# Graph and expert layers: where the rows of the feed-forward part are made ready, and its weights split

**Trace summary.** How to read it: one execution, slowest core, us unless ns; L and a number is a source line. 1 busy time by engine, 2 the same in 40 slices (tenths; PEclk the granted TensorE clock), 3 DMA queues, 4 the chain that set the end, 5 groups by cost and what they waited for, 6 DMA issues and landing times. The chain is left out here.

```text
span 1919.9 us, 37038 instructions
## 1 busy us (share of the span) xinstructions
PE 1695.6 (88%) x13554; PEld 1465.3 (76%) x13554; DVE 1475.2 (77%) x2843; ACT 1106.2 (58%) x2019; POOL 146.6 (8%) x129
## 2 busy tenths in 40 slices
PE   0554899999999999999955999999999999999998
PEld 0433678777777777777834999888888888888887
DVE  4967999999999999999988676555555555555554
ACT  5645755555555555555412777666666666666664
POOL 4675000000000000000031000000000000000000
PEclk9775699999999999999975999999999999999999
DMA  7553636363535454544543000000000000000000
GB/s 206 162 168 111 135 80 139 78 139 82 135 88 129 94 123 100 117 106 111 114 160 101 1 10 9 9 12 1 12 13 1 12 13 1 12 13 1 12 12 12
DMA packets 355283, 136.07 MB, mean 71 GB/s; under 512 B 313111, under 2 KB 351055, under 8 KB 355180
## 3 DMA queue, kind: packets, MB, share of 16 engines
q1 hardware_dynamic: 349580, 118.27, 25.1%
q0 software_dynamic: 5600, 16.44, 3.0%
HBM read 43.10 MB, written 12.92 MB: 29 GB/s over the span
## 5 line engine op out<-in xcount | busy, mean ns | idle before, releaser
L915 PE MATMUL psum<-vring,counts_t 128*128 128x258 f16 x4802 | 611.5, 276 | 72.4 <-DVE acc L1349 62.3
L915 PEld LDWEIGHTS psum<-vring,counts_t 128*128 128x128 bf16 x4802 | 440.1, 98 | 174.4 <-DVE acc L1349 104.1
L695 ACT ACTIVATE counts<-psum 128x392 bf16<-128x392 f32 x800 | 356.7, 495 | 357.0 <-PE psum L901 356.9
L1496 DVE TENSOR_TENSOR h_lo<-relu_out,h_hi 128x512 fp32r<-128x512 f32 (+1 forms) x416 | 273.9, 661 | 352.8 <-ACT h_hi L780 346.2
L778 ACT ACTIVATE relu_out<-psum,bn_cols 128x512 f32<-128x512 f32 (+1 forms) x416 | 315.1, 757 | 291.3 <-PE psum L992 283.6
L1349 DVE TENSOR_TENSOR acc<-acc,psum 128x774 f32<-128x774 f32 (+1 forms) x425 | 387.1, 912 | 15.2 <-PE psum L915 15.0
L780 ACT ACTIVATE h_hi<-psum,bn_cols 128x512 fp32r<-128x512 f32 (+1 forms) x416 | 312.7, 752 | 0.0
L1337 DVE TENSOR_TENSOR hot_lo<-wide_lo,iota_lo 128x1024 bf16<-128x1024 bf16 x400 | 261.7, 674 | 1.5 <-ACT wide_hi L702 1.5
L901 PE MATMUL psum<-hot_hi,hot_lo 128*128 128x98 bf16 x3200 | 220.9, 211 | 15.5 <-ACT counts L695 10.4
L901 PEld LDWEIGHTS psum<-hot_hi,hot_lo 128*128 128x128 bf16 x3200 | 190.3, 99 | 35.5 <-ACT counts L695 9.9
L1337 DVE TENSOR_TENSOR hot_hi<-wide_hi,iota_hi 128x800 bf16<-128x800 bf16 x400 | 214.9, 556 | 0.0
(11 more groups left out here) (166 smaller groups left out, 1589.3 us busy)
## 6 DMA issues: line engine op xcount, KB each, us to landing
values_scratch<-vs SPq DMA_DIRECT2D x7, 906.5 KB, 5.4
x_sb<-in_x_dram SPq DMA_DIRECT2D x7, 896.0 KB, 10.3
x_again<-in_x_dram SPq DMA_DIRECT2D x7, 896.0 KB, 5.2
vring<-values_scratch SPq DMA_DIRECT2D x24, 258.0 KB, 2.7
out_dram<-acc SPq DMA_DIRECT2D x10, 512.0 KB, 2.9
w_stage<-in_L_ffn_W_dram SPq DMA_DIRECT2D x4, 1024.0 KB, 11.6
w_stage<-in_L_ffn_Wo_dram SPq DMA_DIRECT2D x2, 1024.0 KB, 7.3
out_dram<-acc SPq DMA_DIRECT2D x3, 384.0 KB, 2.5
```

The costliest lines, as they stand in the source:

```text
L695: act.activation(counts[par][:, :, u * UC:(u + 1) * UC], src, ACT.Copy).then_inc(cnt_ps_free, 1)
L915: last = pe.matmul(psum[:, 2 + SUM_N * ((slot + par) % 2) + r, 0:VW], counts_t[par][tile][:, hi * P:(hi + 1) * P], vring[par][:, tile, hal ...
L1496: dve.tensor_tensor(h[1][:, m, 0:n * P], relu_out[l][m][:, 0:n * P], h[0][:, m, 0:n * P].bitcast(f32), ALU.subtract).then_inc(h_ready[l], 1)
```

**Old kernel.**

| what | value |
|---|---|
| time, median of 3 | 1923.73 us |
| profiled execution: time, span | 1921.55 us, 1919.9 us |
| TensorE busy | 1695.6 us (88%) |
| VectorE busy | 1475.2 us (77%) |
| ScalarE busy | 1106.2 us (58%) |
| GpSimd busy | 146.6 us (8%) |
| mean granted TensorE clock | 0.952 |
| first of three weight loads issued | 958.60 us from the span's start |
| one step (one expert) of a three-tile chunk on TensorE, in the chain of waits: L1006 at 1062.98, L992 at 1065.11, next L992 at 1068.42 | 2.13 + 2.08 + 2.19 us |

**Computes.**

```python
edge_index = jnp.stack([src, dst])                      # 200000 edges, sorted by dst
x = x + gnn(_layernorm(x), edge_index, ...)             # x is [6250, 256]; returns num / den by node
x = x + ffn(_layernorm(x)[None], ...)[0]

def gnn(x, edge_index, W1, b1, W2, b2):
    row, col = edge_index[0], edge_index[1]
    neigh = x[col]
    w = sigmoid(relu(neigh @ W1 + b1) @ W2 + b2)
    num = segment_sum(neigh * w, row, num_segments=6250)
    den = segment_sum(w, row, num_segments=6250)
    return where(den > 0, num / maximum(den, 1e-12), 0)

def ffn(x, Wr, br, W1, ..., W2, ..., Wo, bo):           # 8 experts, every layer 256 x 256
    w = softmax(mean(x, axis=0) @ Wr + br)
    h = relu(bn1(einsum('bfd,edh->bfeh', x, W1) + b1))
    h = relu(bn2(einsum('bfeh,ehk->bfek', h, W2) + b2))
    y = einsum('bfeh,ehd->bfed', h, Wo) + bo
    return einsum('bfed,fe->bfd', y, w)
```

**Patch.** The first residual, its statistics and the normalising of the first chunk stay among the last sums. The other six residuals leave this place: 42 tiles go in 11 lots of up to four, three lots in a chunk, after experts 2, 4 and 6 of chunks 0 to 3, each with its statistics; their input rows land in `xn2`. Deviations are taken after step (0, 7) for tiles 7 to 18 and after (3, 6) for the others. Weights are loaded by expert, three layers together, each straight into the place of its lo part, so there is no staging; experts 0 and 1 load once the transposes that read that place are done, then 2 and 3, then 4 and 5 after the last pair but one's sums, then 6 and 7 after all sums. GpSimd subtracts in place, by expert. TensorE waits in the first chunk for one more expert at each step, and the first chunk's routing transposes and bias products move into its first step.

```diff
 
 TERM_STEP = 32
 N_STACK = 2 * TERM_STEP + N_EXP
-N_PART = 2 * (LAYERS + 1)
-STAGES = 3
-
-LAST_ORDER = (("sum", 0), ("rows", 0), ("statistics", 0), ("sum", 1), ("sum", 2), ("rows", 1), ("normalise", 0), ("sum", 3),
-              ("sum", 4), ("rows", 2), ("sum", 5), ("sum", 6), ("rows", 3), ("rows", 4), ("split", 0), ("rows", 5),
-              ("shift", 0), ("rows", 6), ("weights", 0))
-
-NORM_AT = {(0, 4): 1, (0, 5): 2, (1, 2): 3, (1, 4): 4, (1, 6): 5, (2, 2): 6}
-NORM_END = {(0, 6): (1, 2), (2, 4): (3, 6)}
+X_FIRST = 7
+X_LOT = 4
+N_XLOT = -(-(NT - X_FIRST) // X_LOT)
+
+LAST_ORDER = (("sum", 0), ("rows", 0), ("statistics", 0), ("sum", 1), ("sum", 2), ("normalise", 0),
+              ("sum", 3), ("sum", 4), ("sum", 5), ("sum", 6))
+
+XLOT_AT = {(c, e): 3 * c + i for c in range(4) for i, e in enumerate((2, 4, 6)) if 3 * c + i < N_XLOT}
+DEV_AT = {(0, 7): (X_FIRST, X_FIRST + 3 * X_LOT), (3, 6): (X_FIRST + 3 * X_LOT, NT)}
 
 
 def program(nc, x, dst, edges, g_w1, g_b1, g_w2, g_b2, f_wr, f_br, f_w1, f_b1, f_g1, f_be1, f_m1, f_v1,
...
@@ -207,7 +207,7 @@
         lists.close()
         first_rows = ExitStack()
         sb(first_rows, "xn2_below", [P, CH, D], f32)
-        x_again = [sb(first_rows, f"x_again{i}", [P, HS, D], f32) for i in range(2)]
+        x_first = sb(first_rows, "x_first", [P, X_FIRST, D], f32)
         first_rows.close()
 
...
@@ -219,12 +219,14 @@
         w_parts = sb(ph3, "w_parts", [P, CH, N_STACK], f32r)
         sb(ph3, "lists_rest", [P, 2 * NPAIR * P + (P + 2 * NHI) * CG - 2 * (CH * D + (LAYERS * KC + 1 + KC) * CH * P + CH * N_STACK)], bf16)
         sb(ph3, "acc_kept", [P, NT, VW], f32)
-        w_split = [[sb(ph3, f"w{l}_{n}", [P, N_EXP, KC, D], f32r) for n in ("hi", "lo")] for l in range(LAYERS + 1)]
+        raw = ExitStack()
+        w_raw = []
+        for e in range(N_EXP):
+            sb(raw, f"w_raw_below{e}", [P, LAYERS + 1, KC, D], f32)
+            w_raw.append(sb(raw, f"w_raw{e}", [P, LAYERS + 1, KC, D], f32))
+        raw.close()
+        w_split = [[sb(ph3, f"w_{n}{e}", [P, LAYERS + 1, KC, D], f32r) for n in ("hi", "lo")] for e in range(N_EXP)]
         xt2, h1 = [None, None], [None, None]
-        stage = ExitStack()
-        sb(stage, "xt2_below", [P, 2 * KC, CH * P], f32)
-        w_stage = [sb(stage, f"w_stage{i}", [P, N_EXP // 2, KC, D], f32) for i in range(STAGES)]
-        stage.close()
         for i in range(2):
             xt2[i] = [sb(ph3, f"xt2_{n}{i}", [P, KC, CH * P], f32r) for n in ("hi", "lo")]
...
@@ -388,11 +391,9 @@
 
             return (SG - OWN_COARSE) * NSG + (SG - OWN_FINE) * (g + 1)
 
-        def weight_part(i):
-
-            l, half = divmod(i, 2)
-            e = slice(half * (N_EXP // 2), (half + 1) * (N_EXP // 2))
-            return (f_w1, f_w2, f_wo)[l][e], w_split[l][0][:, e, :, :], w_split[l][1][:, e, :, :]
+        def x_lot(i):
+            t0 = X_FIRST + i * X_LOT
+            return t0, min(X_LOT, NT - t0)
 
         def rounds(eng, body):
...
@@ -471,21 +472,28 @@
             rounds(sp, body)
 
 
-            def load_rows(s):
-                if s >= 2:
-                    sp.wait_ge(x_again_used, s - 1)
-                sp.dma_start(x_again[s % 2][:, :, :], x_tiles[:, s * HS:(s + 1) * HS, :]).then_inc(x_again_in[s % 2], 16)
-
-            def load_weights(i):
-                if i >= STAGES:
-                    sp.wait_ge(w_ready, i - STAGES + 1)
-                sp.dma_start(w_stage[i % STAGES][:, :, :, :],
-                             weight_part(i)[0].rearrange("e (k p) h -> p e k h", p=P)).then_inc(w_in[i % STAGES], 16)
+            def load_weights(e):
+                for l, w in enumerate((f_w1, f_w2, f_wo)):
+                    sp.dma_start(w_raw[e][:, l, :, :], w[e].rearrange("(k p) h -> p k h", p=P)).then_inc(w_in[e], 16)
+
+            def load_x_lot(i):
+                t0, n = x_lot(i)
+                sp.dma_start(xn2[:, 0:n, :], x_tiles[:, t0:t0 + n, :]).then_inc(x_lot_in, 16)
+
             sp.wait_ge(cnt_ps_free, NPAIR * NU + 2)
-            for load, i in ((load_rows, 0), (load_rows, 1), (load_weights, 0), (load_weights, 1), (load_weights, 2),
-                            (load_rows, 2), (load_weights, 3), (load_rows, 3), (load_weights, 4), (load_rows, 4),
-                            (load_weights, 5), (load_rows, 5), (load_rows, 6)):
-                load(i)
+            sp.dma_start(x_first[:, :, :], x_tiles[:, 0:X_FIRST, :]).then_inc(x_first_in, 16)
+            sp.wait_ge(turned[1], 16 * (NPAIR - 1))
+            load_weights(0)
+            load_weights(1)
+            sp.wait_ge(turned[0], 16 * (NPAIR - 1) + 16 * (NT - 2 * (NPAIR - 1)))
+            load_weights(2)
+            load_weights(3)
+            sp.wait_ge(sum_ps, (NPAIR - 1) * SPR)
+            load_weights(4)
+            load_weights(5)
+            sp.wait_ge(sum_ps, NPAIR * SPR)
+            load_weights(6)
+            load_weights(7)
 
             out_tiles = out.rearrange("(t p) d -> p t d", p=P)
 
@@ -494,6 +502,12 @@
                     c, par, n, t0 = prev
                     sp.wait_ge(rows_ready, c + 1)
                     sp.dma_start(out_tiles[:, bass.ds(t0, n), :], acc[:, bass.ds(t0, n), 0:D]).then_inc(out_done, 16)
+                if isinstance(cur[0], int) and (cur[0], e) in XLOT_AT:
+                    i = XLOT_AT[(cur[0], e)]
+                    sp.wait_ge(xt2_ps, nxt[0] * KC + KC)
+                    if i > 0:
+                        sp.wait_ge(x_used, i + 1)
+                    load_x_lot(i)
             chunks(sp, step)
             c, par, n, t0 = chunk(N_CHUNK - 1, (N_CHUNK - 1) % 2)
...
 
-            for i in range(N_PART):
-                pool.wait_ge(w_hi, i + 1)
-                _, hi, lo = weight_part(i)
-                pool.tensor_tensor(lo, w_stage[i % STAGES][:, :, :, :], hi.bitcast(f32), ALU.subtract).then_inc(w_ready, 1)
+            for e in range(N_EXP):
+                pool.wait_ge(w_hi, e + 1)
+                hi, lo = w_split[e]
+                pool.tensor_tensor(lo[:, :, :, :], w_raw[e][:, :, :, :], hi[:, :, :, :].bitcast(f32), ALU.subtract).then_inc(w_ready, 1)
 
         @block.scalar
...
@@ -727,27 +741,22 @@
                         widen(b + 3, 1 - par)
                     if slot == SPR // 2 and has_next:
                         scale_values(b + 1, 1 - par, 2 if not isinstance(b, int) or b + 2 < NPAIR else NT - 2 * (NPAIR - 1))
+
+            def round_weights(e):
+                act.wait_ge(w_in[e], 16 * (LAYERS + 1))
+                act.activation(w_split[e][0][:, :, :, :], w_raw[e][:, :, :, :], ACT.Copy).then_inc(w_hi, 1)
+
+            def deviations(t0, t1, n):
+
+                act.wait_ge(var2_ready, n)
+                act.activation(rstd[:, t0:t1], mean_var[:, t0:t1, 1], ACT.Sqrt, bias=eps_ln[:, :]).then_inc(std2_ready, 1)
+
             rounds(act, body)
-
-
-            def round_weights(i):
-                act.wait_ge(w_in[i % STAGES], 16 * (i // STAGES + 1))
-                act.activation(weight_part(i)[1], w_stage[i % STAGES][:, :, :, :], ACT.Copy).then_inc(w_hi, 1)
-
-            def deviations(s0, s1, n):
-
-                act.wait_ge(var2_ready, n)
-                tiles = slice(s0 * HS, (s1 + 1) * HS)
-                act.activation(rstd[:, tiles], mean_var[:, tiles, 1], ACT.Sqrt, bias=eps_ln[:, :]).then_inc(std2_ready, 1)
-
-            act.wait_ge(sum_ps, (NPAIR - 1) * SPR)
-            act.wait_ge(turned[(NPAIR - 1) % 2], 16 * (NPAIR - 1) + 16 * (NT - 2 * (NPAIR - 1)))
-            round_weights(0)
-            round_weights(1)
-            deviations(0, 0, 1)
-            round_weights(2)
-            round_weights(3)
-
+            for e in range(4):
+                round_weights(e)
+            deviations(0, X_FIRST, 1)
+            round_weights(4)
+            round_weights(5)
 
             def prep_rows(ch):
...
@@ -782,14 +791,8 @@
 
             first = chunk(0, 0)
             prep_rows(first)
-            round_weights(4)
-            round_weights(5)
+            relu(0, first, 0)
             prep_exp(first)
-            act.wait_ge(x_again_used, NS)
-            act.wait_ge(w_ready, 4)
-            relu(0, first, 0)
-            prep_wt(first)
-            act.wait_ge(w_ready, N_PART)
 
             def step(prev, cur, nxt, e):
                 if e + 1 < N_EXP:
@@ -804,9 +807,13 @@
                         prep_exp(nxt)
                     if e == 4:
                         prep_wt(nxt)
-                if isinstance(cur[0], int) and (cur[0], e) in NORM_END:
-                    s0, s1 = NORM_END[(cur[0], e)]
-                    deviations(s0, s1, 2 + list(NORM_END).index((cur[0], e)))
+                if prev is None:
+                    if e == 0:
+                        prep_wt(cur)
+                    if e in (1, 2):
+                        round_weights(5 + e)
+                if isinstance(cur[0], int) and (cur[0], e) in DEV_AT:
+                    deviations(*DEV_AT[(cur[0], e)], 2 + list(DEV_AT).index((cur[0], e)))
```

(113 more changed lines are left out.)

**Effect.** New time over old: 0.9887, so faster.

The kernel with the change took 1901.86 us, the median of 4 runs (1901.39 to 1903.3), against 1923.52 us of the kernel before on the same chip (1923.23 to 1924.85): a ratio of 0.9887, 95% interval 0.987 to 0.9904, or 21.7 us less. The forecast was 1900 us.

A forecast was written before the change was run, and what follows sets the result against it. The prediction took the vector engine to set the order around the change, with TensorE full afterwards. It summed 1923.7 - 31 (earlier start) + 7 (lot stalls 4, GpSimd 3) = 1900 us, range 1888 to 1911.

The forecast's parts named there:

- rows off the path, 31 us: Between last sums and first expert: with residuals 1 to 6 moved, full TensorE work begins near 1019 instead of 1050 us.
- near 35 us of VectorE work: Residuals 1 to 6 ahead of the first expert: 17.2 + 8.5 + 4 + 5 us leave the path.
- 8.5 us for the fifth residual's row operations: Ahead of the first chunk: the 11.36 us row group beside two GpSimd subtractions gives 8.5 us more off the path.
- 7 us foretold: Inside the chunks: 4 us of TensorE stalls from eleven lots plus 3 us for GpSimd's last two experts come back.
- the 24 us of the forecast: Whole kernel: the forecast's net gain, 31 us of earlier start less 7 us coming back.
- 0.4 us each: Chunks holding lots: each of eleven lots stalls TensorE 0.4 us, 4 us together.
- 3 us for itself: First chunk: subtractions of GpSimd's last two experts now fall beside the vector engine's, costing 3 us.
- its slow rival: First chunk: lot stalls keep the clock at half for part of it, 7 us more, 1932 us; chance of slower 0.05.
- Weights cost TensorE no wait: Weight loads: first start near 958 us as before, later ones land a step or more ahead; waits cost nothing.
- The forecast's strongest rival, 1932 us: Chunks with lots: each lot starves TensorE 2.9 us, 32 us in all, plus 7 us of clock; chance of slower 0.05.

**Why the prediction was right, and what in it was off.**

**The gain: rows off the path, 31 us.** The forecast counted near 35 us of VectorE work that stood between the last sums and the first expert, and 31 us of earlier start. In the traces TensorE began the second expert 31.1 us earlier (1016.99 instead of 1048.09 us). This is the main cause of the measured 21.7 us: six residuals, 42 tiles, no longer run ahead of the feed-forward part. With the rows moved alone, weights staged as before, the kernel took 1905.39 against 1924.26 us, 18.9 us less.

**One term was put down to the rows alone, and either part of the change removes it.** The forecast had 8.5 us for the fifth residual's row operations, 11.36 instead of 2.86 us beside two GpSimd subtractions of 9.14 us. The sum is right, since the change removes it, but moving GpSimd's work removes it as well. With the weights' part alone (residuals where they were) the kernel took 1913.07 against 1924.26 us. The kernel before with only that last pair of subtractions cut down took 1915.0 against 1923.19 us, 8.2 us less. The two parts gain 11.2 and 18.9 us alone, and 21.7 together, not 30.1; that the missing 8.4 us come so near to the 8.2 is in part chance, since the collision told next stands only where both parts are in.

**What comes back: 7 us foretold, 11.3 found.** From the 31.1 us, 21.9 are left when the first chunk's output is stored and 19.8 at the last store. So the 24 us of the forecast were 19.8 in the traces; that the medians, 21.7 us apart, come nearer to it is luck, since the profiled execution of the kernel before was 2.0 us under its median. The forecast spread the loss over the lots, 0.4 us each, and gave GpSimd 3 us for itself. The step that failed is this spreading. In the four chunks that hold lots TensorE waits 6.3 us for `h_lo` in five waits, and 4.1 us of that is one. In the first chunk GpSimd's last two subtractions (3.50 and 3.64 us) hold VectorE: a pair of `h_lo` subtractions takes 3.30 us, which leaves it 1.2 us behind, and an operation of 24 elements takes 2.85 us instead of 0.18. The first lot, 4.2 us long, follows without a gap. Left out singly, either the subtractions or the lot removes the wait: without the two late subtractions it was 0.29 us and the kernel took 1897.48 us; without the first lot TensorE had no idle time there and the kernel took 1896.53 us, both against 1924.26 us of the kernel before on that chip. The other ten lots cost little: the first chunk's output to the second's took 53.9 us before and 54.5 after, the second's to the third's 56.0 and 56.6, the third's to the fourth's 70.5 and 71.5.

**The clock made that wait dearer.** The 18 matmuls of 256 columns behind it took 4.0 us, against 2.25 us for the same 18 behind another wait, at 1081.16: the granted clock was 0.50 there, the level of 1.2 GHz, and 1.00 at 1081. With the four that follow it is 5.2 against 2.9 us, an estimate of 2.3 us more from those rows, so the collision costs 6.4 us. Taking it away gave 4.4 us (subtractions left out) and 5.3 us (lot left out) by the medians, 5.6 and 6.5 by the ratios to the kernel before on each chip. The forecast had a clock loss only in its slow rival.

**A wait that the forecast left out.** The first chunk's bias products now stand in its first step, and TensorE waits 2.6 us there for ScalarE's copy of the turned routing weights, which stands behind ReLU passes that run without a gap until 1022.82 us. In the kernel before such a wait was 1.8 us, lay ahead of the second expert and was part of the late start. The collision (6.4 us), this wait (2.6) and the other four waits for `h_lo` (2.2) make 11.2 of the 11.3 us, but not that exactly: the kernel before lost some 1.5 us after the start of its second expert too (0.4 us of waiting, and matmuls at half clock until 1050.65 us), which stands against the transposes and bias products that now lie behind that start.

**Right as foretold.** Weights cost TensorE no wait: in the kernel after there is none for GpSimd, with the first load issued at 958.4 us. The forecast's strongest rival, 1932 us, needed every lot to starve TensorE for 2.9 us; one of eleven did, and for more, and the others had their room in the step.

The Trainium skill, page "SBUF — State Buffer", section "Who interferes with whom", says that a VectorE instruction with two inputs in SBUF contends with a GpSimd instruction that reads SBUF, and that one with at most one such input, outside the modes that use both ports, does not. The traces agree: beside GpSimd the subtraction with both inputs in SBUF took 2.85 us instead of 0.18, while additions that read one input from PSUM kept their 0.96 us beside a run of four GpSimd subtractions of 13.78 us. The normalising, which reads one large input, was held too, 4.16 instead of 1.05 us for three; whether it ran in such a mode no run shows.

**What to carry to other kernels.**

When work is moved from ahead of a stage into it, add its block to the longest step that it falls in, with everything else that blocks that engine there, and compare with the slack of that one step; a mean cost per block spread over all blocks hides the one that overruns. Two engines' chores that are each harmless alone can be put into the same step by one change: moving one of them a step away is the remedy to try, and no run here tried it. And where two parts of a change each remove the same blocked time, measure each part alone before crediting it.

**What the runs showed of the hardware.**

A small VectorE operation can be held as long as a large one: 24 elements a partition took 2.85 us because GpSimd's subtraction of 1536 had 2.8 us to go, and the seven-element `den` product took 3.04 us beside another. Beside GpSimd's subtractions from 967.03 to 980.81 us the kernel after has both kinds, additions with one input in PSUM that are not held and the `den` product with both in SBUF that is:

```profile
967.03 13.78 POOL L602 TENSOR_TENSOR w_lo<-w_raw,w_hi 128x1536 fp32r<-128x1536 f32 x4 [19.65 <-ACT w_hi L747]
967.04 0.96 DVE L1355 TENSOR_TENSOR acc<-acc,psum 128x774 f32<-128x774 f32 x1 [0.38 <-PE psum L922]
...
977.79 3.04 DVE L1371 TENSOR_TENSOR den<-den 128x7 f32<-128x7 f32 x1
...
988.72 6.92 POOL L602 TENSOR_TENSOR w_lo<-w_raw,w_hi 128x1536 fp32r<-128x1536 f32 x2 [7.92 <-ACT w_hi L747]
...
991.95 4.16 DVE L1398 TENSOR_SCALAR xn<-acc,mean_var,rstd 128x256 f32<-128x256 f32 x3
```

The last two lines show that two large inputs in SBUF are not needed. The normalising, a TENSOR_SCALAR with one such input and two values a partition, took 4.16 us for three, against 1.05 us for three at 1023.48 with GpSimd idle. A TENSOR_REDUCE of 24 elements beside GpSimd kept its 0.18 us. Which operations with one input are held was not tested further.

The clock did not answer the same idle time in the same way each time. Before the first chunk's bias products TensorE was idle for 2.64 us in the kernel after and 2.66 us in the kernel without the late subtractions. In the first they ran at full clock, 0.63 us for three; in the second at half:

```profile
1023.61 1.01 PE L984 MATMUL psum<-bo_parts,expert_wt 72*128 72x256 f32 x3 [2.66 <-ACT expert_wt L776]
```

In the kernel without the first lot the clock fell after 2.55 us of idle time there, to 0.83 in the mean of 1020 to 1030 us. With the rows moved alone it fell after 1.90 us, with another 2.02 us of idle time some 5 us earlier, to 0.66 in the mean of 1030 to 1035 us. So idle times of 1.9 to 2.7 us were followed by half clock in three kernels and by full clock in one.

The dip in the kernel without the late subtractions gives back part of what its missing wait saved, and may be why it gained 4.4 to 5.6 us and not the 6.4 worked out above. That is not shown; the kernel without the first lot, which gained 5.3 us by the medians, had such a dip too.
